# Loading the first weight chunk's four pieces at once, and transposes placed inside the prior tile's products

## The chip, the cores and the metric

The kernel runs on one core of one Trainium2 chip. The metric is device microseconds of one execution of the whole program. All times are in microseconds (us) unless marked ns. The engines are named as the profile names them: PE (TensorE, matrix products), PEld (its weight load), DVE (VectorE), ACT (ScalarE), POOL (GpSimd) and SP (SyncE, which issues most loads and stores).

## The reference

The reference is one layer of a relational graph network with a gate, followed by a mixture of eight experts with a router. Only the first lines of the first half matter here:

```python
x = x + _L0_gnn_ref(_layernorm(x, axis=-1), edge_index, edge_type_8, weight, root, bias, w_gate, b_gate)
# inside: for each of 8 relations r
#   mean of the messages x[src] of relation r at each dst, times weight[r]
x = x + _L0_ffn_ref(_layernorm(x, axis=-1)[None], Wr, br, W1, b1, W2, b2, gamma, beta)[0]
```

x has 1250 rows of 1024. Each weight[r] is 1024 by 1024. The kernel multiplies first and averages afterwards: it computes normalised x times weight[r] for all eight relations, and gathers the resulting rows later.

## The kernel before, in words

The rows of x stand in ten tiles of up to 128 rows (TILES). A weight matrix is cut into two chunks of 512 columns; a chunk is 128 partitions by 4096 numbers, and it is loaded and split in four pieces of 1024 numbers each (PIECES), 512 KB a piece. A product in full precision is made of three products in a reduced format: the operand x is split into a high part (xnT_hi) and a low part (xnT_lo), the weights likewise (w_hi, w_lo), and high times high, high times low and low times high are added up in one bank of PSUM. With eight slices of the inner dimension that is 24 matmuls per tile (product_steps, line 190).

The program is a row of blocks, and all engines meet between two blocks. The change lies in the first block alone (lines 212 to 351), which normalises x, turns it, and computes the products with the first chunk. Call the tiles 0 to 9. For tile m:

- SP loads the rows (load_x, line 223) and the weight pieces (load_piece, line 167). w_raw has two buffers, and piece q goes into buffer q % 2, so pieces 2 and 3 of the first chunk are loaded only when the split of pieces 0 and 1 has freed a buffer (raw_free, line 172). SP's order is: x of tile 0, piece 0, x of tile 1, piece 1, x of tile 2, pieces 2 and 3 behind their waits, x of tile 3. Afterwards SP's loop over the tiles (line 236) loads x of tile m + 4, a piece of the second chunk, and stores the product of tile m after its evacuation.
- DVE computes the statistics (norm_stats, line 149), waits for ACT's square root (line 311), finishes the reciprocal root (rstd, line 157) and writes the normalised rows xn (line 280). In its passes for tiles 0 and 1 it also makes the low parts of the first chunk's pieces (lo_piece, line 183), two pieces in each. From the pass for tile 1 on it makes the low parts of the turned rows of the tile before (lo_parts, line 262).
- ACT computes the square root, then in its passes for tiles 0 and 1 the high parts of two pieces each (hi_piece, line 177), then the high parts of the turned rows of the tile before (hi_parts, line 293, copies in two halves), later a piece of the second chunk in every second pass, and the evacuation of the product of three tiles before (evac, line 300).
- PE transposes tile m against the identity into two banks (lines 345 to 347, eight transposes), and then runs the 24 matmuls of tile m - 1 (products, line 327). Tile 0's matmuls wait for both low halves of its turned rows and for all four pieces, high and low:

```python
pe.wait_ge(lo_done, 2 * (m + 1))
if m == 0:
    pe.wait_ge(w_ready_hi, PIECES)
    pe.wait_ge(w_ready_lo, PIECES)
```

So the order on PE is: transposes 0, transposes 1, products 0, transposes 2, products 1, and so on to transposes 9, products 8, products 9. The tile named work holds the staged products in its first half (stage_y, line 208); its second half is not used in this block. The next block (from line 401) goes on with the other fifteen chunks of the relations and sorts the edges beside them; its chunk of products starts from line 594 on.

Of the kernel before, what the change touches and what calls it, by code (L numbers as in the profile page):

```python
# [12 lines left out]
ACT = mybir.ActivationFunctionType  # L13
AX = mybir.AxisListType

P = 128
N, D, R, E, F = 1250, 1024, 8, 8, 512
HALF = 512
TILES = -(-N // P)
KD = D // P  # L20
# [17 lines left out]
PIECE = 1024  # L38
PIECES = CW // PIECE
# [15 lines left out]
def rows(m):  # L55
    return min(P, N - m * P)


def program(nc, x, src, dst, etype, wchunks, bias, b_gate, wr, br, b1, b2, gamma, beta, out):
    ctx = ExitStack()  # L60
    with ctx:
# [3 lines left out]
        def sem(name):  # L65
            return ctx.enter_context(nc.semaphore(name))
# [11 lines left out]
        w_raw = sb("w_raw", [P, 2, PIECE])  # L78
# [17 lines left out]
        w_hi = weights.enter_context(nc.sbuf_tensor("w_hi", [P, 2, CW], F32R))  # L96
        w_lo = weights.enter_context(nc.sbuf_tensor("w_lo", [P, 2, CW], F32R))
# [13 lines left out]
        xnT_hi = operands.enter_context(nc.sbuf_tensor("xnT_hi", [P, KD, N], F32R))  # L111
# [5 lines left out]

        w_ready_hi, w_ready_lo = sem("w_ready_hi"), sem("w_ready_lo")
        w_loaded = [sem("w_loaded0"), sem("w_loaded1")]

        landed = [sem(f"landed{i}") for i in range(SLOTS)]
        PLACED = [16 * len(range(i, EC, IN_FLIGHT)) for i in range(IN_FLIGHT)]
# [34 lines left out]
        def rstd(v, link, a, rm, to):  # L157
# [6 lines left out]
            link(v.tensor_scalar(w, w, -0.5, 1.5, ALU.mult, ALU.add))  # L164
            link(v.tensor_tensor(to, w, r, ALU.mult))

        def load_piece(sp, c, q):

            sp.dma_start(w_raw[:, q % 2, :], wchunks[bass.ds(c * P, P), q * PIECE:(q + 1) * PIECE])\
                .then_inc(w_loaded[q % 2], 16)  # L170

        def raw_free(sp, piece):

            sp.wait_ge(w_ready_hi, piece - 1)
            sp.wait_ge(w_ready_lo, piece - 1)

        def hi_piece(act, c, s, q):

            act.wait_ge(w_loaded[q % 2], 32 * c + 16 * (q // 2 + 1))
            act.activation(w_hi[:, s, q * PIECE:(q + 1) * PIECE], w_raw[:, q % 2, :], ACT.Copy)\  # L180
                .then_inc(w_ready_hi, 1)

        def lo_piece(v, c, s, q):

            v.wait_ge(w_ready_hi, 4 * c + q + 1)
            v.tensor_tensor(w_lo[:, s, q * PIECE:(q + 1) * PIECE], w_raw[:, q % 2, :],  # L186
                            w_hi[:, s, q * PIECE:(q + 1) * PIECE].bitcast(F32), ALU.subtract)\
                .then_inc(w_ready_lo, 1)

# [12 lines left out]
        def tile_products(pe, s, m, to):  # L202

            for _ in product_steps(pe, s, m, to):
                pass
# [6 lines left out]
        with ExitStack() as stage:  # L212
# [8 lines left out]
            @block.sync  # L221
            def _(sp):
                def load_x(m):
                    sp.dma_start(xa[:rows(m), m % 4, :], x[m * P:m * P + rows(m), :])\
                        .then_inc(x_loaded[m % 4], 16)

                load_x(0)
                load_piece(sp, 0, 0)
                load_x(1)
                load_piece(sp, 0, 1)  # L230
                load_x(2)
                for q in range(2, PIECES):
                    raw_free(sp, q)
                    load_piece(sp, 0, q)
                load_x(3)
                for m in range(TILES):
                    if m + 4 < TILES:

                        sp.wait_ge(xn_ready, m + 1)
                        load_x(m + 4)  # L240
                    if m < PIECES:
                        raw_free(sp, PIECES + m)
                        load_piece(sp, 1, m)
                    sp.wait_ge(evac_done, m + 1)
                    sp.dma_start(y_dram[m * P:m * P + rows(m), 0:HALF], stage_y[:rows(m), m % 4, :])\
                        .then_inc(y_stored[m % 4], 16)
                for q in range(2):
                    raw_free(sp, 2 * PIECES + q)
                    load_piece(sp, 2, q)
# [8 lines left out]
            @block.vector  # L258
            def _(v):
                link = chained(v)  # L260

                def lo_parts(m):
                    for q in range(2):
                        v.wait_ge(hi_done, 2 * m + q + 1)
                        src_t = four(4 + 2 * (m % 2) + q, rows(m))
                        cols = slice(m * P, m * P + rows(m))
                        v.tensor_tensor(xnT_lo[:, 4 * q:4 * q + 4, cols], src_t,
                                        xnT_hi[:, 4 * q:4 * q + 4, cols].bitcast(F32), ALU.subtract)\
                            .then_inc(lo_done, 1)

                for m in range(TILES):
                    a, rm = m % 2, rows(m)
                    v.wait_ge(x_loaded[m % 4], 16 * (m // 4 + 1))
                    norm_stats(v, link, xa[:rm, m % 4, :], a, rm, var_ready)
                    link(v.tensor_copy(mean_all[:rm, m:m + 1], aggr[:rm, a, 0:1]))
                    v.wait_ge(std_ready, m + 1)
                    rstd(v, link, a, rm, rstd_all[:rm, m:m + 1])
                    if m >= 4:
                        v.wait_ge(t_done, m - 3)
                    v.tensor_scalar(xn[:rm, m % 4, :], xa[:rm, m % 4, :], mean_all[:rm, m:m + 1],  # L280
                                    rstd_all[:rm, m:m + 1], ALU.subtract, ALU.mult).then_inc(xn_ready, 1)
                    if m < 2:
                        for q in (2 * m, 2 * m + 1):
                            lo_piece(v, 0, 0, q)
                    if m >= 1:
                        lo_parts(m - 1)
                    if m in (2, 4, 6, 8):
                        lo_piece(v, 1, 1, m // 2 - 1)
                lo_parts(TILES - 1)

            @block.scalar
            def _(act):
                def hi_parts(m):
                    act.wait_ge(t_done, m + 1)
                    for q in range(2):
                        src_t = four(4 + 2 * (m % 2) + q, rows(m))
                        act.activation(xnT_hi[:, 4 * q:4 * q + 4, m * P:m * P + rows(m)], src_t, ACT.Copy)\
                            .then_inc(hi_done, 1)

                def evac(m):  # L300
                    act.wait_ge(mm_done, m + 1)

                    if m >= 4:
                        act.wait_ge(y_stored[m % 4], 16 * (m // 4))
                    act.activation(stage_y[:rows(m), m % 4, :], bank[m % 4][:rows(m), :], ACT.Copy)\
                        .then_inc(evac_done, 1)

                for m in range(TILES):
                    a, rm = m % 2, rows(m)
                    act.wait_ge(var_ready, m + 1)  # L310
                    act.activation(rs[:rm, a, 1:2], rs[:rm, a, 0:1], ACT.Sqrt).then_inc(std_ready, 1)
                    if m < 2:
                        for q in (2 * m, 2 * m + 1):
                            hi_piece(act, 0, 0, q)
                    if m >= 1:
                        hi_parts(m - 1)
                    if m in (2, 4, 6, 8):
                        hi_piece(act, 1, 1, m // 2 - 1)
                    if m >= 3:
                        evac(m - 3)  # L320
                hi_parts(TILES - 1)
                for m in range(TILES - 3, TILES):
                    evac(m)

            @block.tensor
            def _(pe):
                def products(m):

                    pe.wait_ge(lo_done, 2 * (m + 1))
                    if m == 0:  # L330
                        pe.wait_ge(w_ready_hi, PIECES)
                        pe.wait_ge(w_ready_lo, PIECES)

                    if m >= 4:
                        pe.wait_ge(evac_done, m - 3)
                    tile_products(pe, 0, m, bank[m % 4])

                pe.wait_ge(id1, 1)
                for m in range(TILES):
                    pe.wait_ge(xn_ready, m + 1)  # L340

                    if m >= 2:
                        pe.wait_ge(lo_done, 2 * (m - 1))
                    rm = rows(m)
                    for k in range(KD):
                        t = transpose(pe, bank[4 + 2 * (m % 2) + k // 4][:, (k % 4) * P:(k % 4) * P + rm],
                                      xn[:rm, m % 4, k * P:(k + 1) * P], rm)
                    t.then_inc(t_done, 1)
                    if m >= 1:
                        products(m - 1)  # L350
                products(TILES - 1)


        EARLY = 4
# [1508 lines left out]
```

## Time and profile before

| what | us |
|---|---|
| median of 3 runs | 2274.28 |
| lowest and highest of them | 2273.71, 2276.1 |
| the profiled execution, whole | 2276.24 |
| its span, first to last instruction | 2274.5 |
| end of the first block's last evacuation, from the span's start | 86.4 |

The profile was taken of one execution. Its span begins with the first instruction; starts in a timeline are counted from there. A timeline row gives the start, the time taken, the engine, the line of the kernel, the operation, the tile written and the tiles read, how many instructions were merged in the row, and in brackets how long the engine had stood idle before and what released it. A row of several instructions runs from the first one's start to the last one's end.

### The profile page before, as it was taken

The numbers are of one execution on the slowest core, as the hardware profiler recorded it, in microseconds if no ns is written. First come the engines' busy times: TensorE is split into PE (matmuls) and PEld (weight loads), VectorE is DVE, ScalarE is ACT, GpSimd is POOL, SyncE is SP. The second block draws the span as 40 slices with busy tenths as digits, with TensorE's granted clock in tenths as the row PEclk, the third lists the DMA queues.
The fourth block names the chain that finished last, engine by engine and source line by source line (L and its number), as shares of the span: only waits on it lengthen the run. The fifth ranks groups of instructions, "written<-read, shape, count | busy, mean of one in ns | idle before, by whom it ended". The sixth has DMA issues, their size and how long they took to land. (4 is left out here: it accounts for less than half of the span.)

```text
span 2274.5 us, 27801 instructions
## 1 busy us (share of the span) xinstructions
PE 2049.3 (90%) x9485; PEld 1602.7 (70%) x9485; DVE 1338.3 (59%) x2373; ACT 811.9 (36%) x1068; POOL 914.8 (40%) x805
## 2 busy tenths in 40 slices
PE   6999999999999999899899999999898199999910
PEld 5777777877778888777577676676687187888800
DVE  7578589822222222179999989889788422222258
ACT  3211122222222222155555666566443033333311
POOL 0000055556565563077777777677000111000044
PEclk9999999999999999999999999999999599999955
DMA  5222388777777777588988988884464879774073
GB/s 176 99 78 78 126 257 270 233 257 257 259 256 251 258 252 263 177 296 303 315 275 284 326 302 302 302 283 139 125 190 143 348 222 326 291 297 191 38 258 121
DMA packets 159197, 524.55 MB, mean 231 GB/s; under 512 B 33578, under 2 KB 33962, under 8 KB 157024
## 3 DMA queue, kind: packets, MB, share of 16 engines
q1 hardware_dynamic: 84752, 313.16, 38.5%
q0 software_dynamic: 70432, 195.65, 26.6%
q10 hardware_dynamic: 3888, 14.16, 1.6%
q8 instruction: 68, 1.11, 0.2%
q14 instruction: 57, 0.47, 0.1%
HBM read 403.66 MB, written 148.94 MB: 243 GB/s over the span
## 5 line engine op out<-in xcount | busy, mean ns | idle before, releaser
L195 PE MATMUL psum<-w_hi,xnT_hi 128*128 128x512 f32 (+1 forms) x1600 | 423.8, 399 | 12.9 <-PEq L401 6.5
L195 PE MATMUL psum<-w_lo,xnT_hi 128*128 128x512 f32 (+1 forms) x1600 | 423.0, 395 | 0.0
L195 PE MATMUL psum<-w_hi,xnT_lo 128*128 128x512 f32 (+1 forms) x1600 | 415.0, 393 | 0.0
L793 POOL DMA_INDIRECT sorted_rows<-acc x313 | 337.6, 1079 | 116.0 <-issue 83.5
L195 PEld LDWEIGHTS psum<-w_hi,xnT_hi 128*128 128x128 f32 (+1 forms) x1600 | 294.0, 187 | 82.5 <-issue 9.8
L195 PEld LDWEIGHTS psum<-w_lo,xnT_hi 128*128 128x128 f32 (+1 forms) x1600 | 297.3, 186 | 73.5
L195 PEld LDWEIGHTS psum<-w_hi,xnT_lo 128*128 128x128 f32 (+1 forms) x1600 | 296.9, 186 | 73.4
L523 ACT ACTIVATE work<-psum 128x512 f32<-128x512 f32 (+1 forms) x150 | 89.8, 599 | 664.7 <-PE psum L195 664.7
L885 POOL DMA_INDIRECT w_lo<-y_rows,sort_row x176 | 238.0, 1352 | 99.4 <-issue 57.5
L961 DVE SCALAR_TENSOR_TENSOR w_hi<-w_hi,sort_recip,y_hi 128x1024 fp32r<-128x1024 f32 x176 | 223.5, 1282 | 51.4 <-ACT y_hi L916 51.0
L885 POOL DMA_INDIRECT w_hi<-y_rows,sort_row x176 | 226.3, 1286 | 61.3 <-issue 51.7
L916 ACT ACTIVATE y_hi<-w_hi,sort_recip 128x1024 fp32r<-128x1024 f32 x176 | 202.0, 1151 | 117.3 <-PE psum L1010 84.8
L186 DVE TENSOR_TENSOR w_lo<-w_raw,w_hi 128x1024 fp32r<-128x1024 f32 x88 | 107.6, 1223 | 222.8 <-ACT w_hi L180 222.5
L1010 PE MATMUL psum<-y_hi,hot 128*128 128x512 f32 x616 | 217.5, 434 | 8.2 <-DVE acc L929 4.6
L762 DVE TENSOR_TENSOR acc<-acc 128x1024 fp32r<-128x1024 f32 x64 | 78.5, 1227 | 239.0 <-ACT acc L533 207.3
L916 ACT ACTIVATE y_hi<-w_lo,sort_recip 128x1024 fp32r<-128x1024 f32 x132 | 151.9, 1152 | 78.4 <-DVE w_lo L961 41.8
L961 DVE SCALAR_TENSOR_TENSOR w_lo<-w_lo,sort_recip,y_hi 128x1024 fp32r<-128x1024 f32 x132 | 166.4, 1288 | 3.3
L1010 PEld LDWEIGHTS psum<-y_hi,hot 128*128 128x128 f32 x616 | 114.2, 192 | 64.9 <-issue 32.9
L790 POOL TENSOR_TENSOR gate_word<-gate_word 1x1 f32<-1x1 f32 x40 | 12.8, 320 | 330.9 <-DVE acc L730 199.2
L1517 POOL DMA_INDIRECT t_s<-t_rows,token_at x27 | 28.0, 1036 | 283.8 <-PE psum L143 272.6
L929 DVE TENSOR_TENSOR acc<-acc,psum 128x1024 f32 (+2 forms) x108 | 120.6, 1117 | 4.0 <-PE psum L1004 1.9
L1017 PE MATMUL psum<-w_hi,hot 128*128 128x512 f32 x352 | 112.0, 399 | 8.5 <-DVE w_hi L961 8.4
(278 smaller groups left out, 2598.1 us busy)
## 6 DMA issues: line engine op xcount, KB each, us to landing
split_experts<-acc SPq DMA_DIRECT2D x128, 512.0 KB, 3.8
ring<-split_experts SPq DMA_DIRECT2D x16, 4096.0 KB, 14.8
w_raw<-in_wchunks SPq DMA_DIRECT2D x88, 512.0 KB, 4.3
y_rows<-work SPq DMA_DIRECT2D x144, 256.0 KB, 3.1
acc<-in_wchunks SPq DMA_DIRECT2D x64, 512.0 KB, 5.5
o_rows<-o_s ACTq DMA_DIRECT2D x27, 512.0 KB, 3.6
work<-local_rows SPq DMA_DIRECT2D x26, 384.0 KB, 4.0
acc<-in_bias SPq DMA_DIRECT2D x10, 512.0 KB, 4.8
```

Of the source, the lines that this page charges most:

```text
L186: v.tensor_tensor(w_lo[:, s, q * PIECE:(q + 1) * PIECE], w_raw[:, q % 2, :], w_hi[:, s, q * PIECE:(q + 1) * PIECE].bitcast(F32), ALU.subtr ...
L195: i = pe.matmul(to[:rm, :], x_[:, k, m * P:m * P + rm], w_[:, s, k * HALF:(k + 1) * HALF], start=(n == 0), stop=(n == 3 * KD - 1))
L523: act.activation(stage_y[:rows(m), t % 4, :], bank[t % 4][:rows(m), :], ACT.Copy)\
L762: v.tensor_tensor(x_lo, x_raw[:, p % 2, :], x_hi.bitcast(F32), ALU.subtract).then_inc(x_lo_done, 1)
L793: pool.indirect_dma_start(sorted_dram, IndirectOffsetOnAxis(ap=e_dest[:, c:c + 1], axis=0), e_rec[:, c, :], None, bounds_check=BLOCKS * P ...
L885: pool.indirect_dma_start(slot_of(b).bitcast(F32), None, y_dram, IndirectOffsetOnAxis(ap=sort_row[:, j:j + 1], axis=0), bounds_check=R * N ...
L916: act.activation(y_hi[:, n % 2, :], slot_of(b).bitcast(F32), ACT.Copy, scale=sort_recip[:, j:j + 1]).then_inc(hi_done, 1)
L929: v.tensor_tensor(at, at, of, ALU.add).then_inc(acc_done, 1)
L961: v.scalar_tensor_tensor(out=slot_of(b), in0=slot_of(b).bitcast(F32), scalar=sort_recip[:, j:j + 1], in1=y_hi[:, n % 2, :].bitcast(F32), o ...
L1010: o = pe.matmul(bank[2 * h + q], hot[:, h, k, :], y_hi[:, n % 2, q * HALF:(q + 1) * HALF], start=first, stop=False)
L1017: o = pe.matmul(bank[2 * h + q], hot[:, h, k, :], slot_of(b)[:, q * HALF:(q + 1) * HALF], start=False, stop=last)
L1517: pool.indirect_dma_start(t_s[:, b % 2, :], None, t_dram, IndirectOffsetOnAxis(ap=token_at[:, b:b + 1], axis=0), bounds_check=N - 1, oob_i ...
```

## The change

The four pieces of the first chunk are issued right after x of tile 0, ahead of x of tiles 1 to 3. Pieces 2 and 3 go to the second half of the tile work, each with a semaphore of its own, so they wait for no buffer. ACT and DVE split all four pieces in their passes for tile 0, with the copies of tile 0's turned rows between pieces 1 and 2. On PE a function of its own runs tile 0's products in the order high times high, low rows times high weights, high rows times low weights, waiting for each piece and each half of the turned rows at the matmul that first reads it. Transposes 1 now stand behind products 0, and transposes m + 1 stand inside products m, after its first 16 matmuls; the last 8, which read the low part of the rows, wait for it there. The number of matmuls, transposes, loads and stores is the same.

```diff
+        late_loaded = [sem("w_late0"), sem("w_late1")]
...
+        def raw_piece(c, q):
+
+            if c == 0 and q >= 2:
+                return work[:, q * PIECE:(q + 1) * PIECE]
+            return w_raw[:, q % 2, :]
+
         def load_piece(sp, c, q):
 
-            sp.dma_start(w_raw[:, q % 2, :], wchunks[bass.ds(c * P, P), q * PIECE:(q + 1) * PIECE])\
-                .then_inc(w_loaded[q % 2], 16)
+            signal = late_loaded[q - 2] if c == 0 and q >= 2 else w_loaded[q % 2]
+            sp.dma_start(raw_piece(c, q), wchunks[bass.ds(c * P, P), q * PIECE:(q + 1) * PIECE])\
+                .then_inc(signal, 16)
...
                 load_x(0)
-                load_piece(sp, 0, 0)
-                load_x(1)
-                load_piece(sp, 0, 1)
-                load_x(2)
-                for q in range(2, PIECES):
-                    raw_free(sp, q)
+                for q in range(PIECES):
                     load_piece(sp, 0, q)
-                load_x(3)
+                for m in range(1, 4):
+                    load_x(m)
...
-                    if m < 2:
-                        for q in (2 * m, 2 * m + 1):
-                            lo_piece(v, 0, 0, q)
-                    if m >= 1:
+                    if m == 0:
+                        lo_piece(v, 0, 0, 0)
+                        lo_piece(v, 0, 0, 1)
+                        lo_parts(0)
+                        lo_piece(v, 0, 0, 2)
+                        lo_piece(v, 0, 0, 3)
+                    if m >= 2:
                         lo_parts(m - 1)
...
-                    if m < 2:
-                        for q in (2 * m, 2 * m + 1):
-                            hi_piece(act, 0, 0, q)
-                    if m >= 1:
+                    if m == 0:
+                        hi_piece(act, 0, 0, 0)
+                        hi_piece(act, 0, 0, 1)
+                        hi_parts(0)
+                        hi_piece(act, 0, 0, 2)
+                        hi_piece(act, 0, 0, 3)
+                    if m >= 2:
                         hi_parts(m - 1)
...
+                def first_products(to):
+
+                    n, rm = 0, rows(0)
+                    for x_, w_ in ((xnT_hi, w_hi), (xnT_lo, w_hi), (xnT_hi, w_lo)):
+                        for k in range(KD):
+                            if k % 2 == 0 and w_ is w_lo:
+                                pe.wait_ge(w_ready_lo, k // 2 + 1)
+                            elif k % 2 == 0 and x_ is xnT_hi:
+                                pe.wait_ge(w_ready_hi, k // 2 + 1)
+                            if k % 4 == 0 and w_ is w_hi:
+                                pe.wait_ge(lo_done if x_ is xnT_lo else hi_done, k // 4 + 1)
+                            i = pe.matmul(to[:rm, :], x_[:, k, 0:rm], w_[:, 0, k * HALF:(k + 1) * HALF],
+                                          start=(n == 0), stop=(n == 3 * KD - 1))
+                            n += 1
+                    i.then_inc(mm_done, 1)
...
                 pe.wait_ge(id1, 1)
+                turned(0)
+                first_products(bank[0])
+                turned(1)
+                for m in range(1, TILES):
+                    pe.wait_ge(hi_done, 2 * (m + 1))
+                    if m >= 4:
+                        pe.wait_ge(evac_done, m - 3)
+                    steps = product_steps(pe, 0, m, bank[m % 4])
+                    for _ in itertools.islice(steps, 2 * KD):
+                        pass
+                    if m + 1 < TILES:
+                        turned(m + 1)
+                    pe.wait_ge(lo_done, 2 * (m + 1))
+                    for _ in steps:
+                        pass
```

The function turned(m) holds the waits and the eight transposes of lines 340 to 348 as they were.

## Rows read from the trace of the kernel before

**Rows 1.** The page: the span, and the engines' busy time over it.

```profile
span 2274.5 us, 27801 instructions
PE 2049.3 (90%) x9485; PEld 1602.7 (70%) x9485; DVE 1338.3 (59%) x2373; ACT 811.9 (36%) x1068; POOL 914.8 (40%) x805
```

**Rows 2.** Busy time by stretch: window, length, engines' busy time (instructions), granted clock, DMA share, GB/s.

```profile
0.00:20.00 20.00, 3.91 (x16) 3.14 (x16) 11.04 (x26) 6.78 (x9) 0.69 (x6) 1.00 0.76 254
...
6.80:9.40 2.60, 0.96 (x5) 0.99 (x6) 2.46 (x6) 1.06 (x1) 0.00 (x0) 1.00 0.99 405
...
35.20:85.80 50.60, 50.57 (x249) 40.98 (x247) 29.46 (x74) 15.40 (x30) 0.00 (x0) 1.00 0.32 111
```

**Rows 3.** Timeline of PE, from the start into the steady order.

```profile
8.44 1.94 PE L143 MATMUL psum<-ident,acc 128*128 128x128 f32 x8 [8.44 <-DVE acc L280]
15.60 1.97 PE L143 MATMUL psum<-ident,acc 128*128 128x128 f32 x8 [5.21 <-DVE acc L280]
21.47 3.71 PE L195 MATMUL psum<-w_hi,xnT_hi 128*128 128x512 f32 x8 [3.91 <-DVE xnT_lo L267]
25.02 2.02 PE L195 MATMUL psum<-w_lo,xnT_hi 128*128 128x512 f32 x8
26.88 2.02 PE L195 MATMUL psum<-w_hi,xnT_lo 128*128 128x512 f32 x8
28.73 1.03 PE L143 MATMUL psum<-ident,acc 128*128 128x128 f32 x8
29.52 2.10 PE L195 MATMUL psum<-w_hi,xnT_hi 128*128 128x512 f32 x8
...
35.17 1.03 PE L143 MATMUL psum<-ident,acc 128*128 128x128 f32 x8
```

**Rows 4.** Who waited for whom, 0 to 90 us: total, times, longest.

```profile
PE psum L143 <- DVE acc L280: 13.7, 2, 8.4
```

**Rows 5.** Timeline of ACT: pieces split, turned rows copied.

```profile
6.87 1.06 ACT L180 ACTIVATE w_hi<-w_raw 128x1024 fp32r<-128x1024 f32 x1 [0.47 <-DMA w_raw<-in_wchunks]
...
9.47 1.06 ACT L180 ACTIVATE w_hi<-w_raw 128x1024 fp32r<-128x1024 f32 x1 [1.54 <-DMA w_raw<-in_wchunks]
...
17.91 1.06 ACT L180 ACTIVATE w_hi<-w_raw 128x1024 fp32r<-128x1024 f32 x1 [3.31 <-DMA w_raw<-in_wchunks]
...
23.18 1.07 ACT L297 ACTIVATE xnT_hi<-psum 128x512 fp32r<-128x512 f32 x2
...
29.80 1.09 ACT L297 ACTIVATE xnT_hi<-psum 128x512 fp32r<-128x512 f32 x2 [0.44 <-PE psum L143]
```

**Rows 6.** Timeline of DVE: a piece's low part, a tile's normalisation, low parts of rows.

```profile
8.21 1.22 DVE L186 TENSOR_TENSOR w_lo<-w_raw,w_hi 128x1024 fp32r<-128x1024 f32 x1
...
11.71 1.28 DVE L152 BATCH_NORM_STATS2 stats<-acc 128x6 f32<-128x512 f32 x2
...
14.72 0.81 DVE L280 TENSOR_SCALAR acc<-acc,mean_all,rstd_all 128x1024 f32<-128x1024 f32 x1
...
21.34 1.28 DVE L152 BATCH_NORM_STATS2 stats<-acc 128x6 f32<-128x512 f32 x2
...
31.16 1.28 DVE L267 TENSOR_TENSOR xnT_lo<-psum,xnT_hi 128x512 fp32r<-128x512 f32 x2
```

**Rows 7.** Timeline of SP: a load behind raw_free, and ten loads issued in a row.

```profile
9.52 0.33 SPq L169 DMA_DIRECT2D w_raw<-in_wchunks  x1
...
2172.66 5.74 SPq L1744 DMA_DIRECT2D x_s<-x_rows  x10
```

**Rows 8.** Timeline at the end of the first block: last evacuation, next block's first products.

```profile
85.81 0.60 ACT L305 ACTIVATE work<-psum 98x512 f32<-98x512 f32 x1 [4.96 <-PE psum L195]
...
88.27 2.08 PE L195 MATMUL psum<-w_hi,xnT_hi 128*128 128x512 f32 x8 [2.50 <-PEq L212]
```

**Rows 9.** A fall of the clock: busy time by stretch, and PE's timeline.

```profile
963.60:967.00 3.40, 0.00 (x0) 0.00 (x0) 0.00 (x0) 0.00 (x0) 0.00 (x0) 0.51 0.31 88
...
967.20 3.59 PE L195 MATMUL psum<-w_hi,xnT_hi 128*128 128x512 f32 x8 [6.48 <-PEq L401]
```

More of the change, by code:

```diff
@@ L177, in hi_piece @@
         def hi_piece(act, c, s, q):
-            act.wait_ge(w_loaded[q % 2], 32 * c + 16 * (q // 2 + 1))
-            act.activation(w_hi[:, s, q * PIECE:(q + 1) * PIECE], w_raw[:, q % 2, :], ACT.Copy)\
+            if c == 0 and q >= 2:
+                act.wait_ge(late_loaded[q - 2], 16)
+            elif c == 0:
+                act.wait_ge(w_loaded[q], 16)
+            else:
+                act.wait_ge(w_loaded[q % 2], 32 * c + 16 * (q // 2))
+            act.activation(w_hi[:, s, q * PIECE:(q + 1) * PIECE], raw_piece(c, q), ACT.Copy)\
                 .then_inc(w_ready_hi, 1)
@@ L185, in lo_piece @@
             v.wait_ge(w_ready_hi, 4 * c + q + 1)
-            v.tensor_tensor(w_lo[:, s, q * PIECE:(q + 1) * PIECE], w_raw[:, q % 2, :],
+            v.tensor_tensor(w_lo[:, s, q * PIECE:(q + 1) * PIECE], raw_piece(c, q),
                             w_hi[:, s, q * PIECE:(q + 1) * PIECE].bitcast(F32), ALU.subtract)\
@@ L326, in _, with turned @@
             def _(pe):
[L327 to L339, printed above, removed]
+                def first_products(to):
[12 more added lines that the diff above has]
+                    i.then_inc(mm_done, 1)
+                def turned(m):
                     pe.wait_ge(xn_ready, m + 1)
@@ L348, in _ @@
                     t.then_inc(t_done, 1)
-                    if m >= 1:
-                        products(m - 1)
-                products(TILES - 1)
+                pe.wait_ge(id1, 1)
+                turned(0)
[13 more added lines that the diff above has]
+                        pass
         EARLY = 4
```

## The prediction

> **What bounds the kernel now.** I read the page first: PE is busy for 90% of the span [rows 1], so time can be won only where PE stands idle or runs at its lower clock. The busy time by stretch shows such a place at the start: in the first 20 us PE works for 3.91 us, and from 35.2 to 85.8 it works without a gap [rows 2]. PE's timeline then says where the stretch of continuous work begins: transposes 0 at 8.44, transposes 1 at 15.60 after 5.21 idle, products 0 at 21.47 after 3.91 idle, and from there no gap [rows 3]. The list of waits puts 13.7 us of PE's idle time on DVE's normalised rows [rows 4].
>
> Two things hold up products 0. They wait for all four pieces, and piece 3 comes late: its split waits 3.31 us for the load and begins at 17.91 [rows 5], because SP could issue piece 2 only at 9.52, when a buffer was free [rows 7], and piece 3 after that. And the low parts of the turned rows come last. The first eight matmuls of products 0 start 3.55 us before the next eight, every later eight 1.86 apart (25.02 to 26.88) [rows 3]: PE begins at 1.2 GHz and rises to 2.4 GHz by 25.0. The clock column shows 1.00 there, but the same group takes 3.59 us where the column shows 0.51 [rows 9], so I go by the pace.
>
> The first block ends with PE: last evacuation at 85.81, then all engines meet and the next products start at 88.27 [rows 8]. What the block gains, everything behind it should gain.
>
> **The change part by part.** The sum is the time at which products 1 start with products 0 done and PE running on without gaps. Before, that state is reached at 28.73, where transposes 2 begin [rows 3]; products 1 follow them. In the new order products 1 come first and transposes 2 stand inside, so the work left is the same, and the gain is 28.73 less the new start of products 1.
>
> *Loads.* Piece 0 is still second and lands at 6.87. Piece 1 was fourth in the queue and its split began at 9.47 [rows 5]: two transfers of 512 KB in 2.60 us, 1.30 each, at 405 GB/s [rows 2]. So pieces 1, 2, 3 land at 8.17, 9.47, 10.77, and x of tiles 1, 2, 3 at 12.07, 13.37, 14.67. Eight loads stand in SP's queue at once; ten in a row were issued in 5.74 us [rows 7], 0.57 each, so the issue is ahead. The other bound is the 254 GB/s of the first 20 us [rows 2], 2.06 us a load: piece 3 at 13.05, x of tile 1 at 15.1. SP's later loads and stores keep their waits; x of tile 4 and the first piece of the second chunk go out earlier.
>
> *ACT* (a piece 1.06, two copies 1.07 [rows 5]): piece 0 to 7.93, piece 1 8.17 to 9.23. Transposes 0 end at 10.38; the copies begin 0.04 later, as 29.80 follows 28.73 + 1.03 [rows 3, 5]: 10.42 to 11.49. Piece 2 to 12.55, piece 3 to 13.61.
>
> *DVE* (a piece 1.22, both low halves 1.28 [rows 6]): low piece 0 8.21 to 9.43, low piece 1 to 10.65, low halves from the first copy's end at 10.96 to 12.24. Low piece 2 waits for its high part: 12.55 to 13.77, low piece 3 to 14.99. Only now does DVE turn to tile 1. Statistics to normalised rows take 11.71 to 15.53, 3.82 [rows 6]: 14.99 to 18.81. **That is 3.3 us later than before**: the price of splitting all pieces first, and what is queued behind them on DVE is everything of tiles 1 and 2. The statistics of tile 2 start at 18.81; ACT's copies of tile 1 stand behind tile 2's square root and begin 1.84 after that start (21.34 to 23.18 [rows 5, 6]): 20.65 to 21.72.
>
> *PE.* Products 0 start at 10.96 with the first copy. At the lower clock (0.444 each) four matmuls run to 12.74, two with piece 2 to 13.63, two with piece 3 to 14.52. The other sixteen take 3.72 at the upper clock, to 18.24, or 7.10 at the lower, to 21.6. I take the upper, since before PE rose after one group of eight in a row [rows 3] and these also run in a row. Transposes 1 wait for 18.81 and end at 19.84. The copies cannot begin before 20.65, so 0.8 us of lateness here costs nothing. Products 1 start at 21.72. **Gain: 28.73 - 21.72 = 7.0 us.** Products 0 start 10.5 us earlier, but 3.5 of them go to DVE's and ACT's order.
>
> *The steady order.* Before, the copies of a turned tile had the whole product of the tile before to hide under. Now they have only its last eight matmuls: from the start of the transposes 0.79 to the products, plus 1.85 for eight, 2.64. The copies end 1.07 + 1.09 = 2.16 after that start [rows 3, 5]. They fit by 0.48, so nothing is charged; if that cover goes, PE idles in every tile. DVE's pass is 3.82 + 1.28 + 1.22 = 6.32 us with a piece and 5.10 without, against PE's 6.44 a tile [rows 3, 6]; it fits. The low halves are due later than the high ones, so that wait costs nothing.
>
> *Added waits.* Products 0 have twelve waits in place of three, each later tile one more. A group of eight after a wait took 2.10, one without 2.02 [rows 3]: 0 to 0.08 each, up to 1.0 in products 0 (0.8 covered) and 9 x 0.08 = 0.7 later. A wait can't gain anything. I take none, as the queue of the three groups inside a product runs on without a break.
>
> *Two more bounds.* With loads of 2.06 us the split of piece 3 ends at 14.11 and its low part at 15.33, 0.35 later. The other way, neighbouring DVE starts overlap by up to 0.07, some seven times: 0.5 more gain. So the forecast's own gain lies between 7.0 - 0.35 - 0.9 = 5.7 and 7.5.
>
> The profiled execution took 2276.24, its span 2274.5 and 1.74 around it; it is 1.96 above the median. It would take 2269.2; the median of 2274.28 becomes **2267.3**. About 0.2%, 4.5 us, is what a measurement can tell from no change.
>
> **The rivals.** *The clock stays low.* Products 0 now wait piece by piece; should each small gap keep PE at 1.2 GHz, they end at 21.6, transposes 1 take 1.97 to 23.6, the copies end at 24.7, and the first eight of products 1 lose 3.55 - 1.86 = 1.69: as if started at 26.4, a gain of 2.3, median 2272.0. For it: PE started at the lower clock after 3.91 us idle [rows 3], and fell after 6.48 idle [rows 9]. Against it: after 2.50 idle it ran on at the upper clock, 2.08 for eight [rows 8], and at the lower pace the matmuls are slower than the pieces arrive, so I find hardly a gap. The Trainium skill, page TensorE: Matmul & The Clock Gate, section Loop structure matters more than you think, says that waits for loads between matmuls leave the engine cold; by that rule products 0 would stay low and this rival would hold, 2272.0 in place of 2267.3. No row before shows products with such waits between them.
>
> *The copies miss their window.* This is the way to slower. Place: ACT's copies of tile m, line 297, with 0.48 us to spare behind a square root that needs DVE's statistics of the tile after. If DVE reaches those later by a low-part step and a piece, 1.28 + 1.22 = 2.50, PE idles 2.0 in each of the eight tiles 2 to 9: 16 us lost, 2283. It decides from 0.48 + 7.0/8 = 1.36 of lateness. Against it: the loop copies, low halves, piece, statistics, copies is 0.54 + 1.28 + 1.22 + 1.84 = 4.9 against 6.44 a tile.
>
> *The gain is given back behind the block.* Should something outside PE time the next blocks, 2274.3. For it: POOL is busy for 914.8 us of the span [rows 1]. Against it: all engines start from the same meeting [rows 8].
>
> *It doesn't do what it says.* If the eight loads share the engines instead of following one another, all pieces land near 10.8 or later, products 0 wait for the last, and the gain is near 5.7, the end of the forecast's own bounds.
>
> **How the numbers follow.** Forecast, its slow end included, 0.80; low clock 0.09; missed window 0.05; given back 0.06. The forecast's 5.7 to 7.5 gives 2266.8 to 2268.6; the runs spread by -0.6 and +1.8 about their median, so 2266.2 to 2270.4. The range takes in the low clock and half a microsecond below: 2265.7 to 2272.0; what is left out is the other two rivals and a tail, under 2 in 10. Faster by over 0.2% (below 2269.7): 0.78, the forecast less its slowest end. Within 0.2%: 0.17. Slower: 0.05.
>
> **What would show it.** Products 0 starting near 11 and ending at 18 to 20; normalised rows of tile 1 near 18.8; products 1 near 21.7; no idle time on PE behind that; the last evacuation near 79.4. Wrong if eight matmuls of products 0 still take 3.5 us after the first group, if PE idles once per tile for ACT's copies, or if the block ends 7 us earlier and the span doesn't.

## The result, and the profile after

The changed kernel took 2266.52 us in the median of 7 runs (2263.26 to 2274.33), the kernel before 2274.28 (2267.71 to 2276.28, 7 runs): a ratio of 0.9968, 95% interval 0.9953 to 0.9983. A second measurement on another occasion gave 0.9977 (0.9967 to 0.9987; run change_again below). So the change is worth 0.2 to 0.3%, some 5 to 7 us. The profiled execution after took 2265.29 with a span of 2263.5.

The page after, span and busy time, answering to [rows 1]: the work of PE is the same to 0.7 us, so what the span lost is idle time of PE.

```profile
span 2263.5 us, 27800 instructions
PE 2050.0 (91%) x9485; PEld 1603.8 (71%) x9485; DVE 1339.0 (59%) x2373; ACT 812.0 (36%) x1068; POOL 926.6 (41%) x805
```

Busy time by stretch after, answering to [rows 2]:

```profile
0.00:20.00 20.00, 10.16 (x40) 7.86 (x40) 14.21 (x33) 6.78 (x9) 0.69 (x6) 1.00 0.73 262
27.70:78.40 50.70, 50.70 (x250) 41.06 (x248) 33.44 (x86) 15.69 (x32) 0.00 (x0) 1.00 0.39 128
```

The reader sees PE in its new place: in the first 20 us it works for 10.16 instead of 3.91, and from 27.7 on without a gap to the end of the block. The timeline after shows where each step stands; L353 is the matmul of products 0, L208 that of all other products, L144 the transposes, L309 the copies of turned rows, L193 the split of a piece (its high part, on ACT), L199 a piece's low part on DVE, L153 the statistics, L317 the last evacuation.

```profile
7.18 1.06 ACT L193 ACTIVATE w_hi<-w_raw 128x1024 fp32r<-128x1024 f32 x1 [1.00 <-DMA w_raw<-in_wchunks]
...
8.22 1.94 PE L144 MATMUL psum<-ident,acc 128*128 128x128 f32 x8 [8.22 <-DVE acc L289]
...
8.46 1.06 ACT L193 ACTIVATE w_hi<-w_raw 128x1024 fp32r<-128x1024 f32 x1 [0.22 <-DMA w_raw<-in_wchunks]
10.19 1.09 ACT L309 ACTIVATE xnT_hi<-psum 128x512 fp32r<-128x512 f32 x2 [0.67 <-PE psum L144]
...
10.94 3.42 PE L353 MATMUL psum<-w_hi,xnT_hi 128*128 128x512 f32 x8 [0.78 <-ACT xnT_hi L309]
11.16 2.00 ACT L193 ACTIVATE w_hi<-work 128x1024 fp32r<-128x1024 f32 x2
12.26 2.36 DVE L199 TENSOR_TENSOR w_lo<-work,w_hi 128x1024 fp32r<-128x1024 f32 x2
...
14.19 2.01 PE L353 MATMUL psum<-w_hi,xnT_lo 128*128 128x512 f32 x8
14.53 1.28 DVE L153 BATCH_NORM_STATS2 stats<-acc 128x6 f32<-128x512 f32 x2
...
16.04 2.02 PE L353 MATMUL psum<-w_lo,xnT_hi 128*128 128x512 f32 x8
...
18.28 1.28 DVE L153 BATCH_NORM_STATS2 stats<-acc 128x6 f32<-128x512 f32 x2
...
18.42 1.10 PE L144 MATMUL psum<-ident,acc 128*128 128x128 f32 x8 [0.36 <-DVE acc L289]
...
20.14 1.07 ACT L309 ACTIVATE xnT_hi<-psum 128x512 fp32r<-128x512 f32 x2
...
21.26 2.12 PE L208 MATMUL psum<-w_hi,xnT_hi 128*128 128x512 f32 x8 [1.74 <-ACT xnT_hi L309]
...
25.07 1.04 PE L144 MATMUL psum<-ident,acc 128*128 128x128 f32 x8
...
26.22 1.07 ACT L309 ACTIVATE xnT_hi<-psum 128x512 fp32r<-128x512 f32 x2
...
27.79 2.02 PE L208 MATMUL psum<-w_hi,xnT_hi 128*128 128x512 f32 x8
...
78.44 0.60 ACT L317 ACTIVATE work<-psum 98x512 f32<-98x512 f32 x1 [4.94 <-PE psum L208]
...
80.90 2.71 PE L208 MATMUL psum<-w_hi,xnT_hi 128*128 128x512 f32 x8 [2.50 <-PEq L225]
...
83.40 2.97 PE L208 MATMUL psum<-w_lo,xnT_hi 128*128 128x512 f32 x8
...
86.21 2.02 PE L208 MATMUL psum<-w_hi,xnT_lo 128*128 128x512 f32 x8
...
961.33 1.19 PE L208 MATMUL psum<-w_hi,xnT_hi 128*128 128x512 f32 x2 [6.42 <-PEq L434]
```

The reader is to see four things. The splits of pieces 2 and 3 run back to back from 11.16 with no wait for a load. Products 0 start at 10.94 and products 1 at 21.26; between them PE stands idle only 0.36 and 1.74. From 21.26 PE has no idle time, and from 27.79 on the period of a tile is the old 6.44. And at 80.90 the next block starts, 7.37 before 88.27 [rows 8], but its first two groups of eight take 2.50 + 2.81 from start to start where in the kernel before they took 1.92 + 1.86 (starts at 88.27, 90.19 and 92.05): 1.5 us are lost there. The granted clock, the third number from the right in a row of busy time by stretch, shows the same: 1.00 in the kernel before and 0.81 in the changed one below it.

```profile
85.80:96.00 10.20, 7.73 (x34) 6.32 (x35) 1.22 (x3) 1.20 (x2) 1.10 (x7) 1.00 0.76 235
```

```profile
80.80:90.00 9.20, 9.10 (x33) 7.33 (x34) 2.67 (x9) 0.60 (x1) 1.01 (x7) 0.81 0.75 235
```

At the next meeting of the engines 961.33 stands against 967.20 [rows 9], 5.9 earlier.

The two spans differ by 11.0, more than the two medians do (7.8) and more than the block gained. Part of it lies far behind, where PE waits once for a piece of weights. The timeline of the kernel before, and below it that of the changed one, at the same group of products:

```profile
1619.10 3.60 PE L1161 MATMUL psum<-w_hi,opT_hi 128*128 128x512 f32 x8 [2.86 <-DVE w_lo L186]
```

```profile
1609.93 2.08 PE L1194 MATMUL psum<-w_hi,opT_hi 128*128 128x512 f32 x8 [1.47 <-DVE w_lo L199]
```

One execution waited 1.4 us longer and then ran the group at 1.2 GHz, 1.5 longer. No line of the change lies there. The remaining 2.2 us come at several further places. So single executions can't settle a few us of the whole; below, experiments are read by the start of the next block's first products, and only the repeated runs by their time. That start is not fixed either: two profiles of the changed kernel give 80.90 and 82.48 (change_again below). A difference under 2 us is therefore read together with the rows in which it arises.

### The profile page after: what moved, and what is told of

Same layout as the page of the kernel before. It is cut to its first block and busy times, and to the rows that moved or that the text cites. A ratio compares the mean times of both kernels' runs of the same rounds, so it can differ in the third digit from the quotient of the medians.

```text
span 2263.5 us, 27800 instructions
## 1 busy us (share of the span) xinstructions
PE 2050.0 (91%) x9485; PEld 1603.8 (71%) x9485; DVE 1339.0 (59%) x2373; ACT 812.0 (36%) x1068; POOL 926.6 (41%) x805
## 5 line engine op out<-in xcount | busy, mean ns | idle before, releaser
L208 PE MATMUL psum<-w_hi,xnT_hi 128*128 128x512 f32 (+1 forms) x1592 | 420.4, 398 | 10.7 <-PEq L434 6.4
L208 PE MATMUL psum<-w_lo,xnT_hi 128*128 128x512 f32 (+1 forms) x1592 | 422.4, 396 | 0.0
L208 PE MATMUL psum<-w_hi,xnT_lo 128*128 128x512 f32 (+1 forms) x1592 | 413.6, 394 | 0.0
L826 POOL DMA_INDIRECT sorted_rows<-acc x313 | 345.7, 1104 | 115.9 <-issue 85.0
L208 PEld LDWEIGHTS psum<-w_hi,xnT_hi 128*128 128x128 f32 (+1 forms) x1592 | 292.4, 187 | 80.3 <-issue 9.8
L208 PEld LDWEIGHTS psum<-w_lo,xnT_hi 128*128 128x128 f32 (+1 forms) x1592 | 297.1, 187 | 73.5
L208 PEld LDWEIGHTS psum<-w_hi,xnT_lo 128*128 128x128 f32 (+1 forms) x1592 | 294.8, 186 | 72.3
L918 POOL DMA_INDIRECT w_lo<-y_rows,sort_row x176 | 231.5, 1315 | 97.4 <-issue 56.5
L918 POOL DMA_INDIRECT w_hi<-y_rows,sort_row x176 | 232.8, 1323 | 61.3 <-issue 52.3
L199 DVE TENSOR_TENSOR w_lo<-w_raw,w_hi 128x1024 fp32r<-128x1024 f32 x86 | 105.1, 1224 | 218.9 <-ACT w_hi L193 218.5
```

What stands on the lines that cost most here:

```text
L199: v.tensor_tensor(w_lo[:, s, q * PIECE:(q + 1) * PIECE], raw_piece(c, q), w_hi[:, s, q * PIECE:(q + 1) * PIECE].bitcast(F32), ALU.subtract)\
L208: i = pe.matmul(to[:rm, :], x_[:, k, m * P:m * P + rm], w_[:, s, k * HALF:(k + 1) * HALF], start=(n == 0), stop=(n == 3 * KD - 1))
L826: pool.indirect_dma_start(sorted_dram, IndirectOffsetOnAxis(ap=e_dest[:, c:c + 1], axis=0), e_rec[:, c, :], None, bounds_check=BLOCKS * P ...
L918: pool.indirect_dma_start(slot_of(b).bitcast(F32), None, y_dram, IndirectOffsetOnAxis(ap=sort_row[:, j:j + 1], axis=0), bounds_check=R * N ...
```

## Experiments

Theory: the gain is the earlier start of products 1, set by the chain pieces split, tile 1 normalised, tile 2's statistics, copies of tile 1. Rivals: the loads alone or PE's order alone carry it, the waits by piece are covered anyway, or the new order costs in every tile. Next block's start: before 88.27, change 80.90.

**wait_all**: products 0 wait for everything, as before.

```diff
+                    pe.wait_ge(lo_done, 2)
+                    pe.wait_ge(w_ready_hi, PIECES)
+                    pe.wait_ge(w_ready_lo, PIECES)
                     for x_, w_ in ((xnT_hi, w_hi), (xnT_lo, w_hi), (xnT_hi, w_lo)):
                         for k in range(KD):
-                            if k % 2 == 0 and w_ is w_lo:
...
```

> The changed kernel, but products 0 wait for both low halves of tile 0's rows and for all four pieces, high and low, before their first matmul, as before the change. Theory (products 0 are on the path when they start late): they start near 14.7, when low piece 3 is done, run 3.55 + 1.86 + 1.86 to 22.0, transposes 1 and the copies follow to 24.2, so products 1 start near 24.2 instead of 21.26 and the next block's first products near 83.8 instead of 80.90. Rival (DVE's tile 1 and 2 cover it): products 1 within 0.3 of 21.26, next block within 0.3 of 80.90.

Its timeline of PE:

```profile
14.78 3.40 PE L350 MATMUL psum<-w_hi,xnT_hi 128*128 128x512 f32 x8 [4.61 <-DVE w_lo L199]
...
23.94 2.11 PE L208 MATMUL psum<-w_hi,xnT_hi 128*128 128x512 f32 x8 [1.18 <-ACT xnT_hi L309]
...
83.61 2.09 PE L208 MATMUL psum<-w_hi,xnT_hi 128*128 128x512 f32 x8 [2.53 <-PEq L225]
```

Products 1 start at 23.94, the next block at 83.61: the waits by piece and by half of the turned rows are worth 2.7 us of the 7.4. They start products 0 3.8 earlier (14.78 against 10.94), and 1.1 of that is given back at tile 1.

**loads_only**: loads, ACT and DVE of the change, PE's section of before.

```diff
-                turned(0)
-                first_products(bank[0])
-                turned(1)
-                for m in range(1, TILES):
...
+                for m in range(TILES):
+                    pe.wait_ge(xn_ready, m + 1)
...
+                    if m >= 1:
+                        products(m - 1)
+                products(TILES - 1)
```

> The loads and the order on ACT and DVE are those of the change; PE has its old order and products 0 wait for everything. Theory: transposes 1 wait for the rows of tile 1 at 18.4, products 0 start near 19.5 at the lower clock and end near 26.8, transposes 2 begin there instead of at 28.73; the next block starts near 86.3, 2 us before that of the kernel before. Rival (the loads carry the gain): next block below 83.

Transposes 1 came at 18.48, products 0 at 20.10, transposes 2 at 26.50 and the next block at 86.05, 2.2 before that of the kernel before. The rival falls for the loads with the new order on ACT and DVE: with tile 1's transposes ahead of products 0, PE waits for exactly the rows that the new order on DVE makes late. The early loads with the old order on all three engines were not run.

**pe_only**: the kernel before with PE's section of the change, the same lines the other way round.

```diff
-                for m in range(TILES):
-                    pe.wait_ge(xn_ready, m + 1)
...
+                turned(0)
+                first_products(bank[0])
+                turned(1)
```

> PE has the new order and the waits piece by piece; loads, ACT and DVE are as before the change. Theory: the copies of tile 0 stand behind the four pieces on ACT, so products 0 start near 19.4 and end near 26.7, transposes 1 and the copies of tile 1 follow, and products 1 start near 28.9, where before the state of the same work was reached at 28.73: next block near 88.4, no gain. Rival (PE's order carries the gain): next block below 85.

Products 0 at 19.76, products 1 at 29.70, next block at 89.36: slower than before by 1.1. PE's order alone gains nothing. Of the 1.0 over the expectation, 0.8 comes from products 0, 0.36 later than reckoned, and from a second group that still ran partly at the lower clock (2.31 from start to start instead of 1.86). As the clock alone moved this start by 1.6 between two profiles of one kernel, the sign of the 1.1 is not shown.

**old_loads**: all of the change but SP's order.

```diff
                 load_x(0)
-                for q in range(PIECES):
-                    load_piece(sp, 0, q)
-                for m in range(1, 4):
-                    load_x(m)
+                load_piece(sp, 0, 0)
+                load_x(1)
+                load_piece(sp, 0, 1)
+                load_x(2)
+                for q in range(2, PIECES):
+                    raw_free(sp, q)
+                    load_piece(sp, 0, q)
+                load_x(3)
```

> The changed kernel with the old issue order on SP: x of tiles 1 and 2 between the pieces, pieces 2 and 3 only after raw_free, x of tile 3 behind them; buffers, splits and PE's order are those of the change. Theory (the late landing of piece 3 holds DVE, which holds tiles 1 and 2): the split of piece 3 starts near 17.9 as before, statistics of tile 1 near 20.2 instead of 14.53, products 1 near 26.9, next block near 86.5. Rival (the order on DVE and ACT matters, not the loads): products 1 within 1 of 21.26.

Its timeline of PE, with the late split of piece 3 on ACT:

```profile
11.42 2.04 PE L357 MATMUL psum<-w_hi,xnT_hi 128*128 128x512 f32 x4 [1.08 <-ACT xnT_hi L313]
14.85 1.22 PE L357 MATMUL psum<-w_hi,xnT_hi 128*128 128x512 f32 x2 [1.39 <-ACT w_hi L193]
...
18.14 1.06 ACT L193 ACTIVATE w_hi<-work 128x1024 fp32r<-128x1024 f32 x1 [3.34 <-DMA work<-in_wchunks]
...
19.25 1.22 PE L357 MATMUL psum<-w_hi,xnT_hi 128*128 128x512 f32 x2 [3.18 <-ACT w_hi L193]
20.27 3.42 PE L357 MATMUL psum<-w_hi,xnT_lo 128*128 128x512 f32 x8
23.53 2.02 PE L357 MATMUL psum<-w_lo,xnT_hi 128*128 128x512 f32 x8
25.39 1.04 PE L144 MATMUL psum<-ident,acc 128*128 128x128 f32 x8
```

Statistics of tile 1 at 20.37, products 1 at 27.60, next block at 87.25: 6.35 of the 7.37 are gone. Most of the gain needs both: everything but the early loads gives 1.0, the loads with the order on ACT and DVE 2.2. Products 1 came 0.7 later than expected, and not for the reason expected. DVE was late by 5.84 (statistics of tile 1 at 20.37 for 14.53), which would put them at 27.10; but transposes 1 followed products 0 without a gap at 25.39, so PE itself came last. With 1.39 and 3.18 idle between its matmuls it had run products 0 at 1.2 GHz to about 23.

**turn_ahead** and **turn_ahead2** (the same kernel twice): transposes m + 1 ahead of products m.

```diff
                 for m in range(1, TILES):
+                    if m + 1 < TILES:
+                        turned(m + 1)
                     pe.wait_ge(hi_done, 2 * (m + 1))
...
-                    if m + 1 < TILES:
-                        turned(m + 1)
                     pe.wait_ge(lo_done, 2 * (m + 1))
```

> The changed kernel with transposes m + 1 ahead of products m, instead of inside them. Theory (the place inside matters only once, at the start): transposes 2 wait for the rows of tile 2 at 22.1, products 1 start near 22.9 with transposes 2 done, against 21.26 + 0.79 = 22.05 in the change, so the next block starts 0.9 later, near 81.8, and the period of a tile stays 6.44. Rival (the place saves or costs something in every tile): the period differs from 6.44 by 0.1 or more.

> The same kernel as turn_ahead, a second look. There PE stood idle 2.65 ahead of transposes 2 and came back at the lower clock, which cost 2.9 on top of the 0.9 that was expected. If the fall belongs to the length of the idle time, it comes again and the next block starts near 84.7; if it depends on when the idle time falls, it can stay away, and the next block starts near 81.8.

The first one's timeline of PE, then the second's:

```profile
22.28 1.97 PE L144 MATMUL psum<-ident,acc 128*128 128x128 f32 x8 [2.65 <-DVE acc L289]
23.90 3.76 PE L208 MATMUL psum<-w_hi,xnT_hi 128*128 128x512 f32 x8
27.46 2.44 PE L208 MATMUL psum<-w_lo,xnT_hi 128*128 128x512 f32 x8
```

```profile
22.21 1.45 PE L144 MATMUL psum<-ident,acc 128*128 128x128 f32 x8 [2.27 <-DVE acc L289]
23.32 3.42 PE L208 MATMUL psum<-w_hi,xnT_hi 128*128 128x512 f32 x8
26.58 2.01 PE L208 MATMUL psum<-w_lo,xnT_hi 128*128 128x512 f32 x8
```

The period of a tile stayed 6.44, so the place inside costs and saves nothing in the steady order. At the start it saved more than the 0.9 expected. Without it PE waits idle for tile 2's rows, 2.65 and 2.27, and both times the clock fell there (granted 0.50 and 0.58 from 22.2 to 26), which cost 2.9 in the first and 1.6 in the second (next block 84.72 and 83.38 instead of 81.8). The second lies between the two values that were expected for it.

**extra_copies**: two more copies on ACT for tiles 2 to 9. They add work that nothing reads.

```diff
                     act.wait_ge(t_done, m + 1)
+                    for e in range(2 if m >= 2 else 0):
+                        act.activation(spare[:, e, :, 0:rows(m)], four(4 + 2 * (m % 2), rows(m)), ACT.Copy)
```

> The changed kernel with two further copies of half a turned tile on ACT ahead of the two that are used, for tiles 2 to 9, into an unused tile. They add 1.07 to a cover that has 0.5 to spare (transposes to next products 2.72, copies done at 1.15 + 1.07 = 2.22). Theory: PE idles 0.5 to 0.6 in each of eight tiles, period near 7.0, next block 4 to 5 later, near 85.4. Rival (the copies are far from the path): period 6.44 and next block within 0.3 of 80.90.

The timeline of PE; seven tiles, not the eight expected, show idle times of 0.30 to 0.34 like this one:

```profile
32.25 1.03 PE L144 MATMUL psum<-ident,acc 128*128 128x128 f32 x8
...
35.44 2.12 PE L208 MATMUL psum<-w_hi,xnT_hi 128*128 128x512 f32 x8 [0.30 <-ACT xnT_hi L313]
```

The period became 7.00 (28.44 to 35.44), 0.56 longer, and the next block started at 85.14. Of the 1.07 added, about 0.5 was covered, as reckoned: the copies do bound PE once that much is gone. The lateness of the square root, by which the prediction had them miss their window, was not tried.

**act_first**: ACT's copies of tile m - 1 ahead of tile m's square root.

```diff
                     a, rm = m % 2, rows(m)
+                    if m >= 2:
+                        hi_parts(m - 1)
                     act.wait_ge(var_ready, m + 1)
...
-                    if m >= 2:
-                        hi_parts(m - 1)
```

> The changed kernel with ACT's copies of tile m - 1 ahead of the square root of tile m in every pass from tile 2 on. Theory (the copies of tile 1 wait for tile 2's square root): they begin at the end of transposes 1, 19.55 instead of 20.14, products 1 start near 20.65 and the next block 0.6 earlier, near 80.3. Rival (the later square root holds up DVE's rows and then PE): next block at 80.90 or later.

Transposes 1 at 18.97, products 1 at 21.24, next block at 80.91. The execution began 0.55 late (transposes 0 at 8.77 instead of 8.22); counted from there products 1 come 0.57 and the next block 0.54 earlier than in the change, as expected; without that correction the run looks like its rival. The later square root did hold DVE up, for as long as 1.8 at a time where the change shows 0.3, but no wait of PE came of it.

**early_tile1** and **early_again** (the same kernel twice): act_first, and

```diff
                         lo_parts(0)
+                    if m == 1:
                         lo_piece(v, 0, 0, 2)
                         lo_piece(v, 0, 0, 3)
...
                     for x_, w_ in ((xnT_hi, w_hi), (xnT_lo, w_hi), (xnT_hi, w_lo)):
+                        if w_ is w_lo:
+                            turned(1)
```

> As act_first, and DVE normalises tile 1 before it makes low pieces 2 and 3, and transposes 1 stand inside products 0, after its first 16 matmuls. Theory: rows of tile 1 near 15.9, transposes 1 near 16.0 under the pieces, the last eight matmuls of products 0 wait for low pieces 2 and 3 (17.0 and 18.2) and end near 19.2, products 1 start there; rows of tile 2 then come late by 0.4. Next block near 79.2, 1.6 before the change, and the time near 2264.9, about 0.41% below the kernel before. Rival (DVE becomes the bound): products 1 near 19.2, but PE idles behind tiles 1 and 2 and the next block starts at 80.5 or later.

> The same kernel as early_tile1, beside the change on one chip. Next block near 78.5, 2.4 before the change. If that passes to the end, the median is 2 to 3 below that of the change; if the clock at later meetings moves the time as much, the two medians don't differ clearly.

Timeline of PE of the first:

```profile
16.22 1.03 PE L144 MATMUL psum<-ident,acc 128*128 128x128 f32 x8
17.01 2.12 PE L356 MATMUL psum<-w_lo,xnT_hi 128*128 128x512 f32 x8
18.97 2.01 PE L208 MATMUL psum<-w_hi,xnT_hi 128*128 128x512 f32 x8
...
78.51 3.36 PE L208 MATMUL psum<-w_hi,xnT_hi 128*128 128x512 f32 x8 [2.50 <-PEq L225]
81.67 2.35 PE L208 MATMUL psum<-w_lo,xnT_hi 128*128 128x512 f32 x8
```

From its first product PE has no idle time in the block; next block at 78.51 and 79.02, 2.4 and 1.9 before the change. In the change transposes 1 wait for DVE's rows and products 1 for ACT's copies (the brackets at 18.42 and 21.26); with three edits together, the order on ACT, the order on DVE and the place of transposes 1, both waits are gone. act_first puts the share of ACT's order at 0.55; the other two were not separated. The 0.5 between the two profiles is the clock, which rose later in products 0 of the second. In time the kernel gave 0.997 (0.9958 to 0.9982) and 0.9968 (0.9954 to 0.9981) of the kernel before, less than the 0.41% expected, though both intervals reach it, and no clear difference from the change.

**change_again**: the change itself, beside early_again and warm_gap.

> The changed kernel itself, beside the next two on one chip. Next block near 80.9; time 0.2% to 0.45% below the kernel before. The first two groups of the next block take 3.8 together where the clock holds over the meeting of the engines and up to 5.6 where it falls.

Timeline of PE, and below it the busy time by stretch, whose third number from the right is the granted clock:

```profile
18.45 1.10 PE L144 MATMUL psum<-ident,acc 128*128 128x128 f32 x8
21.28 3.68 PE L208 MATMUL psum<-w_hi,xnT_hi 128*128 128x512 f32 x8 [1.74 <-ACT xnT_hi L309]
...
82.48 3.53 PE L208 MATMUL psum<-w_hi,xnT_hi 128*128 128x512 f32 x8 [2.50 <-PEq L225]
```

```profile
21.20:24.80 3.60, 3.52 (x9) 2.81 (x9) 3.56 (x6) 0.98 (x2) 0.00 (x0) 0.53 0.00 0
```

The waits of 1.74 and 2.50 are as in the first profile, but the clock fell in the 1.74 before products 1 and again before the next block. Products 0 ended 0.3 later here, so the wait ahead of transposes 1 had shrunk from 0.36 to under 0.1. The first fall put the block's end at 82.48, 1.6 late. Time: 2269.55 against 2275.03, 0.9977 (0.9967 to 0.9987).

**warm_gap**: early_tile1 with eight matmuls behind products 9 whose result nothing reads.

```diff
+                for k in range(KD):
+                    pe.matmul(bank[4], xnT_hi[:, k, 0:P], w_hi[:, 0, k * HALF:(k + 1) * HALF],
+                              start=(k == 0), stop=(k == KD - 1))
```

> As early_tile1, with eight further matmuls behind products 9, into a bank that nothing reads, so that PE works on during the last evacuation and the meeting of the engines. They end 1.9 after products 9, before the meeting, so the next block starts at 78.5 as before. Theory (the idle 2.50 ahead of the next block lets the clock fall in some executions): idle is 0.6 and the first two groups of the next block take 1.93 + 1.86. Rival (the fall there has another cause): they take 5 or more again in the profile.

Timeline of PE:

```profile
79.86 2.09 PE L208 MATMUL psum<-w_hi,xnT_hi 128*128 128x512 f32 x8 [0.65 <-PEq L225]
```

In this profile the fall stayed away. That is what the idle time as cause would give, but one profile doesn't show it: four of the thirteen profiles with the full idle time have no fall either. The block's end came 1.3 late here, because the clock rose late in products 0 (the second group of eight took 2.98 from start to start). Time: 2266.42, 0.9963 (0.9949 to 0.9977), the lowest median, but its interval overlaps that of the change.

The runs with a single time took 2266.59 (act_first) to 2277.30 us (pe_only), each less than the kernel before beside it; nothing is read from these single times.

## Why the prediction was right, and where it was not

*Loads.* Right: pieces 1 to 3 followed one another and no split of pieces 2 and 3 waited; the slower bound of 2.06 us a load did not occur. old_loads shows the term: 6.35 us.

*ACT and DVE.* Right in order and size: statistics of tile 1 at 14.53 for 14.99, statistics of tile 2 at 18.28 for 18.81, copies of tile 1 at 20.14 for 20.65. About half of the difference is x of tile 0, which landed 0.22 earlier in this execution (transposes 0 at 8.22, [rows 3] 8.44), the rest the overlap of neighbouring starts (two splits 2.00, not 2.12).

*PE.* Right: products 0 at 10.94 (10.96, in part by luck: the copies began 0.23 earlier than reckoned, and products 0 followed them by 0.75, not 0.54), the last group's end at 16.04 + 2.02 = 18.06 (18.24), transposes 1 at 18.42, products 1 at 21.26 (21.72). The gain at the block's end was 7.37 for 7.0.

*The steady order.* Right: transposes to next products 2.72, copies done after 1.15 + 1.07 = 2.22, 0.50 to spare for 0.48. extra_copies used it up and PE stood still.

*Added waits.* Right at nothing: the period stayed 6.44.

*"What the block gains, everything behind it should gain."* This step failed, a term of the sum put at nothing that measured 1.5 us. The first two groups of the next block ran partly at 1.2 GHz in both profiles of the change, 1.5 us lost each, and not in that of before. I had read the 2.08 behind an idle time of 2.50 [rows 8] as a sign that such a gap leaves the clock alone. It was one draw: of thirteen profiles with 2.50 to 2.53 idle there, nine show the fall. So the nearness of the median, 2266.52 for 2267.3, is in part luck: less the 1.5 lost at the meeting, the block's 7.4 would leave 5.9, near the 5.2 of the second measurement, and the first measurement's median gained 7.8.

*The rival of the low clock.* It didn't come where it was looked for: products 0 rose to the upper level by the end of their first group in both profiles of the change. The sum counted on that rise, and it isn't certain: in early_again, turn_ahead2 and warm_gap, whose products 0 start the same way, the second group took 2.21, 2.52 and 2.98 from start to start instead of 1.86. And the clock did fall in the wait before products 1 in one of the two profiles, 1.6 us, which my sum put at the upper level without a term for it. The Trainium skill, page TensorE: Matmul & The Clock Gate, section Loop structure matters more than you think, says that long waits for loads between matmuls leave PE cold. old_loads agrees, with waits of 1.39 and 3.18 and products 0 at 1.2 GHz to about 23. In the change no wait shows inside products 0, as the pieces arrive faster than PE at 1.2 GHz uses them, so it does not come under that rule, though the prediction took it to.

*The other rivals.* Neither the missed window nor loads that share the queue were seen. A full giving back was not seen; the falls of the clock gave back 1.5 us of the gain in the first profile of the change and 3.2 in the second. The second measurement's 0.9977, 5.2 us, would fit that, but how often the executions of the kernel before meet such falls stays open, and the spread between executions is as large as the difference.

## What to carry to other kernels

When an early load lets an engine start sooner, follow what now stands ahead of the next tile on the other engines: products 0 came 10.5 us earlier, the block's gain was 7.4, and the order on DVE and ACT with the place of transposes 1 held most of the rest (2.4 in early_tile1). Loads and the order that uses them have to change together; here the loads with the order on ACT and DVE gave 2.2, everything but the loads 1.0, and PE's order alone nothing. A short gain at the start is worth checking at the next idle time of PE, where the clock may take part of it back.

## What was not expected of the hardware

The same idle time of 2.50 to 2.53 us at the meeting of the engines let PE come back at 2.4 GHz in four profiles and at 1.2 GHz in nine. With 1.74 idle behind eight transposes it fell in one profile of the change (group of eight 3.68) and not in the other (2.12), nor in extra_copies with 1.73 (2.12). What tells the one case from the other isn't settled. At the meeting the work just ahead is an unbroken row of matmuls in all thirteen profiles. At the 1.74 the profile that fell had stood idle less just before, under 0.1 ahead of the transposes instead of 0.36. With idle time cut to 0.65 the fall stayed away in the one profile taken.
